# Row normalising of three batches from VectorE to GpSimd, and a wait before the rotation of the keys

## The diff under test

VectorE keeps only the normalising in iteration 0, of batch 1. The rows of batches 2 and 3, and of the first chunk of the second feed-forward stage, are normalised by GpSimd at step (3, 9), right behind their deviation and ahead of GpSimd's later masks. For all batches but the first, the first product of the rotation of the keys also waits for the split of the row maxima of the running batch's first group.

```diff
-NORMALIZE_AT = [(0, 0), (0, 0), (0, 1), (0, 1)]
+SECOND_NORMALIZE_AT = [(0, 0), (0, 1)]
...
                 def iteration(b):
                     for slot, i in STEPS:
-                        if present("x", b):
-                            for t in range(NT):
-                                if (slot, i) == NORMALIZE_AT[t]:
-                                    normalize_tile(b + B + 1, (b + 1) % B, t)
+                        if b == 0 and (slot, i) in SECOND_NORMALIZE_AT:
+                            for t in range(2):
+                                normalize_tile(B + 1, 1, 2 * i + t)
...
+            def normalize(n, c, before):
+
+                pool.wait_ge(rstd_done, n + 1)
+                pool.wait_ge(xT_ready, KC * n)
+                pool.wait_ge(x_done, PRIMED + X_PER_CHUNK * (before + c + 1))
+                for t in range(NT):
+                    pool.tensor_scalar(xn[:, t, :], X[:, tiles(c, t, 1), :].rearrange("p a c -> p (a c)"),
+                                       mean[:, t:t + 1], rstd[:, t:t + 1], ALU.subtract, ALU.mult).then_inc(xn_done, 1)
...
                     if nb > 0:
                         pool.wait_ge(written[pos], 16 * PARTS * nb)
+                    if nb > 0 and pos == KV_TILE:
+                        pool.wait_ge(ml_done, PRIMED + KV * (nb - 1) + 1)
                     pool.tensor_tensor(q_cos[pos], q_raw[:, pos, :], cs[:, 0, :], ALU.mult).then_inc(rope_ab[pos], 1)
...
                         if (slot, i) == DEVIATION_AT and present("x", b + 1):
                             deviation(b + B + 2)
+                            normalize(b + B + 2, (b + 2) % B, B if b + 2 == B else 0)
```

## The program it belongs to

```python
def _layernorm(x, axis=-1, eps=1e-05):
    m = jnp.mean(x, axis=axis, keepdims=True)
    v = jnp.var(x, axis=axis, keepdims=True)
    return (x - m) / jnp.sqrt(v + eps)
...
    q = _rope(q)
    k = _rope(k)
...
    scores = jnp.einsum('bhqd,bhkd->bhqk', q, k) * scale
    scores = jnp.where(causal, scores, jnp.finfo(scores.dtype).min)
    attn = jax.nn.softmax(scores, axis=-1)
    y = jnp.einsum('bhqk,bhkd->bhqd', attn, v)
    return y @ Wproj
...
x = x + 0.5 * _L0_ffn_ref(_layernorm(x, axis=-1), ...)
x = x + _L0_attn_ref(_layernorm(x, axis=-1), ...)
x = x + 0.5 * _L0_ffn_ref(_layernorm(x, axis=-1), ...)
```

## The kernel as it stood

| | before |
|---|---|
| median of 3 runs | 418.21 us |
| profiled execution, its own time | 415.7 us |
| its span in the trace | 414.0 us |
| mean granted TensorE clock | 0.958 |
| TensorE busy | 351.6 us (85%) |
| VectorE busy | 285.6 us (69%) |
| ScalarE busy | 216.8 us (52%) |
| GpSimd busy | 202.2 us (49%) |

### Profiler output for the unedited kernel

The page is one execution under the profiler, slowest core; times in us unless marked ns, Lnnn a source line. Parts: engine busy times, 40 slices in busy tenths (PEclk is TensorE's granted clock), DMA queues, the critical chain, the costliest instruction groups (busy, mean ns, idle before and its releaser), DMA issues. The chain is left out here.

```text
span 414.0 us, 6791 instructions
## 1 busy us (share of the span) xinstructions
PE 351.6 (85%) x2375; PEld 235.9 (57%) x2375; DVE 285.6 (69%) x582; ACT 216.8 (52%) x387; POOL 202.2 (49%) x240
## 2 busy tenths in 40 slices
PE   1787999998387878899888998899998699999991
PEld 1776878877253425554545545444543587777781
DVE  4864589878579757798587985978731366868632
ACT  2656343546124754577545775567665246363450
POOL 6138255588606781567705787033222054444441
PEclk9999899999687888999999999999999999999996
DMA  8900000113642423235222453111000000101011
GB/s 257 282 2 1 0 2 0 28 27 125 221 124 64 123 93 119 66 110 171 79 80 65 121 163 100 58 41 40 4 3 0 2 1 2 51 2 51 2 52 54
DMA packets 24307, 28.79 MB, mean 70 GB/s; under 512 B 5072, under 2 KB 20432, under 8 KB 24272
## 3 DMA queue, kind: packets, MB, share of 16 engines
q1 hardware_dynamic: 24272, 28.33, 22.8%
HBM read 13.44 MB, written 11.53 MB: 60 GB/s over the span
## 5 line engine op out<-in xcount | busy, mean ns | idle before, releaser
L923 DVE TENSOR_REDUCE mneg<-bank 128x1 f32<-128x384 f32 (+3 forms) x176 | 106.7, 636 | 35.9 <-PE bank L612 35.2
L1159 ACT ACTIVATE pT<-bank 128x512 f32<-128x512 f32 x160 | 90.4, 595 | 45.7 <-PE bank L636 45.3
L1279 POOL TENSOR_TENSOR hl<-hf,hh 128x512 fp32r<-128x512 f32 (+1 forms) x48 | 64.9, 1353 | 83.1 <-ACT hh L1096 83.1
L1327 POOL TENSOR_SCALAR_AFFINE_SELECT pT<-pT 128x512 f32<-128x512 f32 x64 | 39.8, 637 | 75.9 <-ACT pT L1159 75.7
L607 PE MATMUL bank<-kst,qst 96*128 96x128 bf16 (+3 forms) x256 | 65.4, 315 | 13.1 <-DMA qst<-expand 6.9
L415 PE MATMUL bank<-xh,guh 128*128 128x512 f32 x176 | 71.1, 404 | 2.8 <-DVE hf L814 1.8
L417 PE MATMUL bank<-xl,guh 128*128 128x512 f32 x176 | 69.5, 395 | 0.0
L636 PE MATMUL bank<-qst,kst 99*128 99x512 bf16 (+3 forms) x256 | 62.0, 307 | 6.1 <-ACT pT L1159 3.7
L814 DVE SCALAR_TENSOR_TENSOR hf<-bank,s_gu,sg 128x512 f32<-128x512 f32 (+1 forms) x48 | 35.8, 745 | 40.2 <-ACT sg L1088 25.6
L1096 ACT ACTIVATE hh<-hf 128x512 fp32r<-128x512 f32 (+1 forms) x48 | 30.3, 631 | 55.1 <-DVE hf L814 48.4
L415 PE MATMUL bank<-dh,hh 128*128 128x256 f32 (+1 forms) x192 | 50.9, 298 | 8.9 <-POOL hl L1279 8.7
(11 more groups left out here) (128 smaller groups left out, 524.0 us busy)
## 6 DMA issues: line engine op xcount, KB each, us to landing
qst<-expand SPq DMA_DIRECT2D x16, 384.0 KB, 4.0
expand<-parts SPq DMA_DIRECT2D x12, 384.0 KB, 3.0
q_swap<-q_raw SPq DMA_DIRECT2D x24, 128.0 KB, 2.3
expand<-parts SPq DMA_DIRECT2D x12, 256.0 KB, 3.2
out_dram<-X SPq DMA_DIRECT2D x4, 512.0 KB, 3.2
X<-L_attn_x_dram SPq DMA_DIRECT2D x1, 1536.0 KB, 9.4
expand<-parts SPq DMA_DIRECT2D x12, 128.0 KB, 3.5
kst<-expand SPq DMA_DIRECT2D x4, 384.0 KB, 3.7
```

The costliest lines, as they stand in the source:

```text
L923: dve.tensor_reduce(mneg[:, g % 2, heads[0]:heads[-1] + 1, j], acc[:, 0:keys * len(heads)].rearrange("p (a k) -> p a k", k=keys), AX.X, AL ...
L1159: act.activation(pT[:, g % 2, i, :], p_bank[w % P_BANKS][:, :], ACT.Exp, scale=float(HD) ** -0.5).then_inc(exp_done, 1)
L1279: pool.tensor_tensor(hl[0:rows, i, :], hf[0:rows, i % 2, :], hh[0:rows, i, :].bitcast(F32), ALU.subtract).then_inc(hl_done, 1)
L1327: pool.affine_select(out=view, in_=view, compare_op=ALU.is_ge, fill=0.0, base=0, pattern=[[0, count], [1, P]], channel_multiplier=-1).then ...
```

## Timing with the edit

Change in run time: -1.1%.

The changed kernel takes 413.10 us (median of 16 runs, 409.46 to 415.61), the kernel before 418.11 us (16 runs beside them, 413.65 to 423.34). The ratio is 0.9885, 95% interval 0.9854 to 0.9917: the change makes the kernel 1.15% faster, about 4.8 us (the medians lie 5.0 us apart). In the profiled execution the span went from 414.0 to 412.6 us, busy VectorE from 285.6 to 278.4 us and busy GpSimd from 202.2 to 216.5 us.

The account below looks back on a forecast made before the run. The prediction took no engine to be full in attention; a loop of TensorE, VectorE and ScalarE sets the end. Wait 1.4 us plus normalising 2.2 us made 3.6 us, so 418.2 becomes 414.6 us, range 411.8 to 418.0.

Parts of the forecast that it names:

- collision of split and rotation: Split of the row maxima beside GpSimd's products: undisturbed, its four operations would take about 0.9 us instead of 3.5.
- term for the wait: Wait before the keys' rotation: VectorE gets some 2.6 us back, but only 0.7 us counted in each of two batches, 1.4 us.
- term for the normalising: Normalising moved to GpSimd: TensorE's transposes get rows sooner, 1.5 us freed at two boundaries, 0.3 at a third; 2.2 us counted.
- The 0.3 us that I allowed for the start of iteration 1: Normalising, third boundary, where GpSimd's new work overlaps a split: perhaps 0.3 us freed.

## Afterwards

### Why the prediction was right or wrong

**The cause.** The kernel went from 418.1 to 413.1 us. An attention iteration has four slots, each closed by VectorE's split of the row maxima into three bf16 parts. The main part is the wait: GpSimd's rotation of the keys used to run beside VectorE's split of the row maxima and stretched it from 0.80 to 3.51 us, in two iterations. TensorE's next scores waited 1.32 us for VectorE behind the stretched split; behind the short one they do not wait. Without that overlap the two slots concerned last 10.35 us instead of 11.98 and 12.03, 3.3 us in all, of which the next slots give back 0.4. The second part, 2 x 0.98 us, is the normalising that VectorE no longer does at the start of two iterations. With the wait alone the kernel took 415.8 us, with the move alone 415.0 us, of 418.3 before.

**The direction, the time and the collision of split and rotation.** The prediction of 414.6 us, faster, held, though its term for the wait was 1.5 us too small and its term for the normalising 0.2 too large. What also held is the reading that the split would be undisturbed and VectorE get some 2.6 us back (measured 2.7). That it is the overlap and not the delay shows where the rotation waited only for the last row maximum, so that it ran beside the split, 0.55 us later than before: the split was stretched to 2.9 us again, TensorE's scores still waited 1.07 us for VectorE, and the slots gained 0.25 and 0.65 us.

The Trainium skill's page "SBUF — State Buffer", section "Who interferes with whom", says that VectorE and GpSimd share a port pair, that a VectorE instruction with two SBUF inputs, or a copy or cast in a mode that uses both ports, contends with a GpSimd instruction that reads SBUF, and that the later one blocks until the other ends. On the rotation's products this trace agrees: three of the split's four operations start during a product and end when it ends (a cast of 0.17 us took 0.91); the fourth, which started 0.01 us ahead of a product, took its usual 0.18. Reductions from PSUM beside the same products kept their 0.6 to 0.7 us in the kernel after (two at 173.56 took 1.28).

**What the returned time is worth: the term that was mis-sized.** I counted only 0.7 us for the wait in each of the two slots, because ScalarE's high part of the keys (the first of their three bf16 parts) could not start much sooner. It measured 1.63 and 1.68 us, net of the next slot 1.4 and 1.5. The high part did start only 0.43 us sooner, counted from the split, so that reading held, but it does not set the slot's length. In the slot before the change VectorE is busy for 11.58 of 11.98 us, and TensorE's scores wait for it: VectorE was the limit. After it, by busy time, TensorE is, with 10.02 of 10.35 us. TensorE's scores start 1.51 us sooner behind the split's first operation, nearly all of what the slot won. So the slot shrank by what VectorE gave back, down to TensorE's own work, and the exponentials ahead of the high part ran back to back at 175.71 instead of with a gap of 1.33 us before 175.73.

**The normalising: a sum near the measured one, by the wrong reason.** I counted 2.2 us, as the transposes would no longer wait 1.5 us for the rows; measured are 1.96 us. But that was luck in the number: with VectorE given about as much other work at the same place (two row maxima computed twice), and GpSimd's rows and the transposes as early as in the changed kernel, the gain was gone (13.25 and 11.30 us, 13.33 and 11.38 before the change). In the changed kernel the slots shrank with VectorE's time, 10.28 to 9.26 us busy in the first of them. The wait of an in-order TensorE for its transposes was not what set the slot's end. The 0.3 us that I allowed for the start of iteration 1 did not come: its first slot took 15.53 us, against 15.38 before, both at a granted clock of 0.89.

**GpSimd's price.** I took 0.65 us for GpSimd's normalising of a tile of 128x256; it measured 1.22 us, 4.86 for four. The rows were so late that the transposes still waited 0.56 us for GpSimd. It cost nothing beyond that, since GpSimd had room: the mask behind it starts at 211.38 instead of 206.46, yet from 205 to 225 us masks are waited for 0.2 us only, as before.

**What one profile would have said.** The two profiled executions differ by 1.4 us of span only, as stretches at a lower granted clock took back more than half of the gain in the second of them. The slots at full clock, and many runs, gave the 4.8 us.

### What to carry to other kernels

A short operation on VectorE that a trace shows at several times its usual duration, ending with a GpSimd operation, can be worth a wait that moves the GpSimd work behind it, if VectorE is the busiest engine of that stretch and another engine waits for it there. To price what returns, look at which engine fills the stretch (here VectorE 97%, then TensorE 97%) rather than at one wait in an in-order queue. Measure by marks that repeat in each iteration, and compare only stretches at the same granted clock.

### What the runs showed of the hardware

A GpSimd subtract-and-multiply of 128x256 with two scalars per partition took 1.22 to 1.23 us in all 12 tiles of the kernel after, nearly the 1.28 us of a product of 128x512.

It also disturbed VectorE less than a product did. In the kernel after, during the third of the four tiles that start at 206.56 (by 1.22 us each from about 209.0 to 210.2) a cast at 209.71, a subtraction of two SBUF tiles at 209.91 and a cast at 210.12 took their usual 0.17 to 0.18 us; only the subtraction at 210.33, soon after the start of the fourth tile, took 0.44. The Trainium skill's page "SBUF — State Buffer", section "Who interferes with whom", has the loser blocked for the whole instruction; for this GpSimd operation the trace doesn't bear that out, and the measurement decides.
